# A hidden-layer ring in SBUF beside its PSUM ring, casts shared by ScalarE and VectorE, and one routing product moved between engines

### What is the reference?

```python
x = x + xattn(layernorm(x), ctx)                 # q, k, v, softmax, output projection
xt = layernorm(x).reshape(1024, 128)
logits = xt @ Wg; gates = softmax(logits)
idx1, idx2 = the two largest per token           # w1, w2: their gates, normalised
pos1, pos2 = place of the token in its expert's queue (cumsum of the masks); kept if < C = 512
h  = gelu(einsum('ecd,edf->ecf', xe, W1) + b1)   # xe: the tokens gathered by expert and place
ye = einsum('ecf,efd->ecd', h, W2) + b2
out = x + ye[idx1, pos1] * w1 * keep1 + ye[idx2, pos2] * w2 * keep2
```

### What does the change do?

Gelu's output goes to a new ring h_raw in SBUF, from which the high and low parts are made; up(n) waits for Gelu of step n - 4 alone, and Gelu for the low part of step n - 4. VectorE makes h_hi in every even step from unit 4 (step 16) on; before, it did so in the last step of units 8 to 10. VectorE makes row_parts[:, 0] itself. Its compare for spot_of moves from step 8 to a function of its own at step 9, and invert_choices from step 8 to step 9. ScalarE's xe_hi copy comes one step earlier, and GpSimd splits w1 of expert 5 ahead of its last norm2.

```diff
--- before.py
+++ after.py
@@ -178,6 +178,7 @@
         w2_lo = sb("w2_lo", [P, EXPERTS, HCH * EMB], f32r)
         h_hi = sb("h_hi", [P, RING, HALF], f32r)
         h_lo = sb("h_lo", [P, RING, HALF], f32r)
+        h_raw = sb("h_raw", [P, RING, HALF])
         xe_hi = sb("xe_hi", [P, 2, CAPACITY], f32r)
         xe_lo = sb("xe_lo", [P, 2, CAPACITY], f32r)
         y_sb = sb("y_sb", [P, Y_RING, HALF])
@@ -249,12 +250,13 @@
 
 
 
-        CHOICE_AT, SECOND_AT, SPOTS_AT, CHUNKS_AT, ROWS_AT, ROOT_AT, GATES_AT, KEPT_AT = 5, 6, 7, 8, 11, 12, 13, 14
-        TANH_AT, SQUARE_AT, PLACE_AT, INVERT_AT = 11, 13, 6, 8
+        CHOICE_AT, SECOND_AT, SPOTS_AT, CHUNKS_AT, MODS_AT, ROWS_AT, ROOT_AT, GATES_AT, KEPT_AT = \
+            5, 6, 7, 8, 9, 11, 12, 13, 14
+        TANH_AT, SQUARE_AT, PLACE_AT, INVERT_AT = 11, 13, 6, 9
         WARM_UP = 7
 
 
-        DVE_HIGH, DVE_HIGHS_FROM = HCH - 1, 8
+        DVE_HIGH, DVE_HIGHS_FROM = 0, 4
 
 
         def expert_of(m):
@@ -271,7 +273,7 @@
 
         SPARSE_UNITS = [m for m in range(UNITS) if sparse(m)]
         XE_TURN_AT = {HCH * m - 5: m for m in SPARSE_UNITS}
-        XE_HIGH_AT = {n + 3: m for n, m in XE_TURN_AT.items()}
+        XE_HIGH_AT = {n + 2: m for n, m in XE_TURN_AT.items()}
         XE_LOW_AT = {n + 3: m for n, m in XE_TURN_AT.items()}
         COPY_OUT_AT = {HCH * (m + 1) + 2: m for m in range(UNITS - 1)}
         TURN_AT = {max(KEPT_AT - 2 + 2 * m, HCH * (m + 1)): m for m in range(UNITS - 1)}
@@ -289,6 +291,14 @@
                     (TILES + 2, MIDDLE): [4], (TILES + 2, LAST): [5], (TILES + 3, FIRST): [6]}
         DRAIN_DOWN = {(TILES + 1, LAST): [0], (TILES + 2, MIDDLE): [1], (TILES + 2, LAST): [2],
                       (TILES + 3, MIDDLE): [3]}
+
+        def by_dve(n):
+
+            return n % 2 == DVE_HIGH and n >= HCH * DVE_HIGHS_FROM
+
+        def dve_highs(n):
+
+            return sum(map(by_dve, range(n + 1)))
 
         def drained(steps):
             return sum(map(len, steps.values()))
@@ -405,7 +415,7 @@
             link(nc.gpsimd.tensor_copy(place_bf[:], small_i[:]))
             nc.gpsimd.tensor_copy(spot[:], place_bf[:].unsqueeze(2).broadcast_to([P, P, CHOICES])).then_inc(spots_set, 1)
             link(nc.gpsimd.iota(small_i[:, 0:1], [[0, 1]], base=0, channel_multiplier=1))
-            link(nc.gpsimd.tensor_copy(token[:], small_i[:, 0:1]))
+            nc.gpsimd.tensor_copy(token[:], small_i[:, 0:1]).then_inc(tokens_set, 1)
             pool.wait_ge(consts_set, 1)
 
             def root(s):
@@ -504,14 +514,8 @@
             split_w2(4)
             norm2(5)
             norm2(6)
+            split_w1(5)
             norm2(7)
-            split_w1(5)
-
-            pool.wait_ge(chunks_done, 1)
-            flat3 = "p j n e -> p (j n e)"
-            nc.gpsimd.tensor_scalar(row_parts[:, 0].rearrange(flat3), in_chunk[:].rearrange(flat3), token[:, 0:1], 1.0,
-                                    ALU.mult, ALU.mult).then_inc(parts_done, 1)
-
             split_w2(5)
 
             def fetch_rows(i):
@@ -619,14 +623,16 @@
                 m, c, r = n // HCH, n % HCH, n % RING
                 act.wait_ge(up_done, n + 1)
                 at = expert_of(m) * HCH + c
-                nc.scalar.activation(score[:, r, :], score[:, r, :], ACT.Gelu,
+                if n >= RING:
+                    act.wait_ge(h_done, n - (RING - 1))
+                nc.scalar.activation(h_raw[:, r, :], score[:, r, :], ACT.Gelu,
                                      bias=B("b1")[:, at:at + 1]).then_inc(gelu_done, 1)
-                if c == DVE_HIGH and HCH * DVE_HIGHS_FROM <= n < STEPS - 1:
+                if by_dve(n):
                     return
                 act.wait_ge(gelu_done, n + 1)
                 if n >= RING:
                     act.wait_ge(down_done, n - (RING - 1))
-                nc.scalar.activation(h_hi[:, r, :], score[:, r, :], ACT.Copy).then_inc(h_hi_done, 1)
+                nc.scalar.activation(h_hi[:, r, :], h_raw[:, r, :], ACT.Copy).then_inc(h_hi_done, 1)
 
             def high_xe(m):
 
@@ -809,7 +815,7 @@
             def low(r, high_done, count):
 
                 dve.wait_ge(high_done, count)
-                nc.vector.tensor_tensor(h_lo[:, r, :], score[:, r, :], h_hi[:, r, :].bitcast(f32),
+                nc.vector.tensor_tensor(h_lo[:, r, :], h_raw[:, r, :], h_hi[:, r, :].bitcast(f32),
                                         ALU.subtract).then_inc(h_done, 1)
 
             for k in range(TILES + 4):
@@ -910,6 +916,8 @@
             def chunks_of_choices():
 
                 dve.wait_ge(ends_set, 3)
+                dve.wait_ge(tokens_set, 1)
+                flat3 = "p j n e -> p (j n e)"
                 at = r_pm[:].rearrange("p c (t e) -> p (c t) e", e=EXPERTS)[:, :, SPARSE_EXPERTS[0]:SPARSE_EXPERTS[-1] + 1]
                 link(nc.vector.tensor_tensor(
                     below[:, 1:], at.unsqueeze(1).broadcast_to([P, SLOT_CHUNKS, CHOICES, SPARSE]),
@@ -923,6 +931,11 @@
                                         row_base[:].unsqueeze(1).unsqueeze(3)
                                         .broadcast_to([P, SLOT_CHUNKS, CHOICES, SPARSE]), ALU.mult)\
                     .then_inc(parts_done, 1)
+                nc.vector.tensor_scalar(row_parts[:, 0].rearrange(flat3), in_chunk[:].rearrange(flat3), token[:, 0:1],
+                                        None, ALU.mult).then_inc(parts_done, 1)
+
+            def mods_of_choices():
+
                 dve.wait_ge(spots_set, 1)
                 nc.vector.tensor_tensor(spot_of, spot[:], r_mod[:].unsqueeze(1).broadcast_to([P, P, CHOICES]),
                                         ALU.is_equal).then_inc(spots_done, 1)
@@ -1011,20 +1024,18 @@
                         last.then_inc(out_ready, 1)
 
             routing = {CHOICE_AT: [shift_logits, first_choice], SECOND_AT: [second_choice_a, second_choice_b],
-                       SPOTS_AT: [spots_of_choices], CHUNKS_AT: [chunks_of_choices], ROOT_AT: [root_of_exp],
+                       SPOTS_AT: [spots_of_choices], CHUNKS_AT: [chunks_of_choices], MODS_AT: [mods_of_choices], ROOT_AT: [root_of_exp],
                        ROWS_AT: [rows_of_choices], GATES_AT: [gates_of_choices], KEPT_AT: [gates_within_capacity]}
             for n in range(drained(DRAIN_LOW), STEPS):
                 m, r = n // HCH, n % RING
-                if n % HCH == DVE_HIGH and HCH * DVE_HIGHS_FROM <= n < STEPS - 1:
+                if by_dve(n):
 
                     dve.wait_ge(gelu_done, n + 1)
                     dve.wait_ge(down_done, n - (RING - 1))
-                    nc.vector.tensor_copy(h_hi[:, r, :], score[:, r, :]).then_inc(h_hi_dve_done, 1)
-                    low(r, h_hi_dve_done, m - DVE_HIGHS_FROM + 1)
-                elif n >= HCH * DVE_HIGHS_FROM:
-                    low(r, h_hi_done, n + 1 - (m - DVE_HIGHS_FROM))
+                    nc.vector.tensor_copy(h_hi[:, r, :], h_raw[:, r, :]).then_inc(h_hi_dve_done, 1)
+                    low(r, h_hi_dve_done, dve_highs(n))
                 else:
-                    low(r, h_hi_done, n + 1)
+                    low(r, h_hi_done, n + 1 - dve_highs(n))
                 for step in routing.get(n, []):
                     step()
                 if n in COMBINE_AT:
@@ -1159,7 +1170,7 @@
                     if sparse(m):
                         pe.wait_ge(xe_done, sparse_index(m) + 1)
                 if n >= RING:
-                    pe.wait_ge(h_done, n - (RING - 1))
+                    pe.wait_ge(gelu_done, n - (RING - 1))
                 cc = slice(c * P, (c + 1) * P)
                 if sparse(m):
                     m_hi, m_lo = xe_hi[:, m % 2, :], xe_lo[:, m % 2, :]
```

### Where does the old version spend its time?

How to read it: one execution, slowest core, us unless ns; L and a number is a source line. 1 busy time by engine, 2 the same in 40 slices (tenths; PEclk the granted TensorE clock), 3 DMA queues, 4 the chain that set the end, 5 groups by cost and what they waited for, 6 DMA issues and landing times.

```text
span 145.5 us, 2960 instructions
## 1 busy us (share of the span) xinstructions
PE 126.6 (87%) x1053; PEld 97.0 (67%) x1053; DVE 104.5 (72%) x224; ACT 92.2 (63%) x173; POOL 96.3 (66%) x139
## 2 busy tenths in 40 slices
PE   6876779759999989999959989999999999999930
PEld 2345557648777767876757867878787877878710
DVE  1469886969999667739884896686565665758583
ACT  4254525324254388759925978787978879778950
POOL 8648999987788784260186777789947465572360
PEclk9999999999999999999987999999999999999996
DMA  4995002454223231112003223345001000000913
GB/s 114 243 344 177 0 7 89 135 145 125 55 94 105 82 103 46 36 41 72 0 0 90 50 48 52 51 50 27 0 0 50 18 17 25 8 9 15 271 47 99
DMA packets 15789, 10.69 MB, mean 73 GB/s; under 512 B 1456, under 2 KB 14384, under 8 KB 15776
## 3 DMA queue, kind: packets, MB, share of 16 engines
q1 hardware_dynamic: 14464, 8.67, 20.8%
q0 software_dynamic: 1024, 1.49, 6.9%
q10 hardware_dynamic: 288, 0.37, 1.0%
HBM read 7.39 MB, written 3.74 MB: 76 GB/s over the span
## 4 chain that ended last, share of the span: by engine, by line
PE 36%; POOL 21%; DVE 18%; issue 8%; DMA 3%; ACT 3%; POOLq 0%; DVEq 0%; SPq 0%
PE score L1046 6%; PE score L1048 5%; PE score L1047 5%; PE bank L1048 4%; PE bank L1046 4%; POOL w_lo L473 4%; PE bank L1047 4%; DVE shifted L770 3%; DVE h_lo L812 2%; PE bank L1285 2%; POOL shifted L553 2%; POOL xrow L488 2%; POOL w_hi L470 2%; DMA shifted<-mixed_rows 2%; DVE mx L759 2%
## 5 line engine op out<-in xcount | busy, mean ns | idle before, releaser
L812 DVE TENSOR_TENSOR h_lo<-score,h_hi 128x512 fp32r<-128x512 f32 x48 | 32.7, 687 | 19.0 <-ACT h_hi L629 18.7
L622 ACT ACTIVATE score<-score,pb 128x512 f32<-128x512 f32 x48 | 31.8, 662 | 13.7 <-PE score L1048 12.4
L608 ACT ACTIVATE probs<-bank 128x512 f32<-128x512 f32 x24 | 13.5, 596 | 23.6 <-PE bank L1117 23.6
L629 ACT ACTIVATE h_hi<-score 128x512 fp32r<-128x512 f32 x45 | 26.9, 598 | 1.4
L540 POOL DMA_INDIRECT mixed_rows<-xn,row_of x16 | 15.9, 992 | 10.1 <-DVE xn L973 6.4
L473 POOL TENSOR_TENSOR w_lo<-w_raw,w_hi 128x512 fp32r<-128x512 f32 x16 | 20.5, 1283 | 1.3
L1046 PE MATMUL bank<-h_hi,w_lo 128*128 128x512 f32 x48 | 19.5, 407 | 0.0
L1048 PE MATMUL bank<-h_hi,w_hi 128*128 128x512 f32 x48 | 19.1, 399 | 0.0
L1047 PE MATMUL bank<-h_lo,w_hi 128*128 128x512 f32 x48 | 19.0, 396 | 0.0
L1046 PE MATMUL score<-x_hi,w_lo 128*128 128x512 f32 x32 | 14.4, 451 | 0.0
L1117 PE MATMUL bank<-cst,shifted 128*128 128x128 f32 x96 | 13.5, 277 | 0.7 <-ACT probs L608 0.7
(11 more groups left out here) (165 smaller groups left out, 259.7 us busy)
## 6 DMA issues: line engine op xcount, KB each, us to landing
w_raw<-in_w SPq DMA_DIRECT2D x16, 256.0 KB, 2.9
x_rows<-xrow SPq DMA_DIRECT2D x17, 64.0 KB, 1.6
mixed_rows<-y_sb SPq DMA_DIRECT2D x4, 256.0 KB, 5.2
shifted<-mixed_rows SPq DMA_DIRECT2D x4, 256.0 KB, 3.7
X<-in_x SPq DMA_DIRECT2D x2, 256.0 KB, 4.3
mixed_rows<-xn,row_of POOLq DMA_INDIRECT x16, 2.2
out<-X SPq DMA_DIRECT2D x1, 256.0 KB, 2.3
out<-X SPq DMA_DIRECT2D x2, 128.0 KB, 1.8
```

The costliest lines, as they stand in the source:

```text
L622: nc.scalar.activation(score[:, r, :], score[:, r, :], ACT.Gelu, bias=B("b1")[:, at:at + 1]).then_inc(gelu_done, 1)
L629: nc.scalar.activation(h_hi[:, r, :], score[:, r, :], ACT.Copy).then_inc(h_hi_done, 1)
L812: nc.vector.tensor_tensor(h_lo[:, r, :], score[:, r, :], h_hi[:, r, :].bitcast(f32), ALU.subtract).then_inc(h_done, 1)
```

### How long did it take before?

| | before |
|---|---|
| median of 3 runs | 147.89 us (146.83 to 147.91) |
| profiled execution, its own time | 147.54 us |
| its span | 145.5 us |
| TensorE matmuls busy | 126.6 us, 87% of the span |
| VectorE / ScalarE / GpSimd busy | 104.5 / 92.2 / 96.3 us |
| mean granted TensorE clock | 0.981 |

### What happened to the run time?

The kernel now needs 3.2% more time.

| | before | after |
|---|---|---|
| median, measured side by side | 147.36 us (146.49 to 147.91) | 152.00 us (151.35 to 152.93) |
| profiled execution, its own time | 147.54 us | 151.55 us |
| its span | 145.5 us | 149.7 us |
| TensorE matmuls busy | 126.6 us | 126.5 us |
| VectorE / ScalarE / GpSimd busy | 104.5 / 92.2 / 96.3 us | 113.5 / 87.7 / 100.8 us |

The ratio of the times is 1.0325 (95% interval 1.0237 to 1.0413): the change makes the kernel 3.3% slower. Ratios and their intervals are estimated from the fast runs alone, and can differ by some tenths of a percent from the quotient of the medians. TensorE does the same work and waits longer for it. VectorE has 9.0 us more, GpSimd 4.5 us more.

A forecast was written before the change was run, and what follows sets the result against it. Around step 8 TensorE was the limit, waiting on a relay through VectorE and GpSimd. The hole's 3.8 us less 0.9 us remaining wait gave 2.9, of which 2.6 was kept: 145.3 us, range 143.6 to 147.0.

The forecast's parts named there:

- the rest should move little: Later stretch: TensorE full in most of it, tail moving with ScalarE's 0.68 us y copy; little change expected.
- a small help: Score banks: they come free at Gelu instead of at the low part; a small gain, no size given.
- its one way to a slower kernel: VectorE's two-SBUF-operand low part delays GpSimd's row transfers and the compare, so the clock falls: 149 us, slower chance 0.07.
- The routing term: Around step 8: VectorE making row_parts itself shortens TensorE's wait; 2.9 us estimated, 2.6 kept.
- the hole: TensorE's 1.57 us idle before sixteen small matmuls near step 8, with slow matmuls behind; worth about 3.8 us.
- The alternate casts: From unit 4 on, every second cast goes to VectorE, which has room; no cost given.

The follow-up runs named there:

- the routing part alone: Kernel before with only VectorE making row_parts[:, 0] and the compare and sixteen small matmuls in step 9: 144.97 us, ratio 0.9868.

### Why was the prediction wrong?

The prediction was 145.3 us, 1.4% faster; measured was a slowdown of 3.3%, 152.0 against 147.4 us.

**The main cause is one line of the schedule that the prediction never priced.** ScalarE's copy of xe_hi was moved from behind the y copy to one step ahead of it. ScalarE takes its work in the order of its program. The copy reaches the head of that order before TensorE has turned xe, and the next Gelu and the y copy wait behind it. TensorE then waits for the y copy, and VectorE's xe_lo comes late behind the Gelu's cast and low part. That one line put into the kernel before makes 151.4 us out of 146.7, ratio 1.031; taken out of the changed kernel it leaves 146.8 us, ratio 1.001. With Gelu in the score bank the changed kernel takes 149.4 us with the line and 143.7 without. In the trace of the changed kernel it is a wait of 0.45 us for the y copy and one of 0.60 us for xe_lo, which was 0.27 before, in a gathered unit; put into the kernel before, it stretches such a unit from 6.90 to 8.04 us. The step that failed is the sentence "the rest should move little": it held TensorE to be full in the later stretch, took that as slack for all that feeds it, and so put the moved copy at nothing. Full meant only that each copy came just in time. The trace of the kernel before had the rows to ask what an earlier xe_hi must wait for:

```profile
101.26 0.60 ACT L629 ACTIVATE h_hi<-score 128x512 fp32r<-128x512 f32 x1
101.93 0.66 ACT L622 ACTIVATE score<-score,pb 128x512 f32<-128x512 f32 x1
...
103.11 0.68 ACT L644 ACTIVATE y_sb<-bank,pb 128x512 f32<-128x512 f32 x1
103.69 0.60 ACT L636 ACTIVATE xe_hi<-bank 128x512 fp32r<-128x512 f32 x1
```

One step earlier the copy stands between the first two of these rows, at 101.9 us, but TensorE turned xe only at 102.41 us, in 0.6 us. The copy would have had to wait 1.1 us there, and in the changed kernel it waited 1.12 us at this place.

**The second cause, 2.6 to 3.1 us by the medians, is the collision of VectorE with GpSimd.** It comes with the new ring in SBUF, which the prediction's sum took for "a small help". The prediction named such a collision as its one way to a slower kernel, but looked for it at GpSimd's row transfers and at the compare, and gave the slower side 7 chances in 100. It came at GpSimd's splitting of weights into high and low parts. Beside it a low part from h_raw took 0.98 to 1.75 us in place of 0.69, a cast up to 1.54 where the same cast alone took 0.43, and GpSimd's subtraction 1.3 to 1.8 us. Of the sixteen row fetches in the changed kernel only two were stretched by more than 0.05 us, from 1.01 to 1.19 and 1.26 us, and the compare kept its 1.22 us. With Gelu written to the score bank the changed kernel took 149.4 us in place of 152.0; with the xe_hi copy also in its old place, 143.7 in place of 146.8. These two runs also put the old waits of Gelu and of the up product back; that the collision is what they take away is read from the durations in the traces. No run moved GpSimd's splits out of the way by themselves. A first part of the collision comes early: GpSimd's small operations in the second layernorm of the last tile took 0.55 and 0.98 us in place of 0.23 and 0.57 beside low parts, and with a weight split put ahead of them TensorE got the last x2 turn about 1.0 us later (64.28 against 63.26). With Gelu in the score bank, and the split still ahead, the turn was at 63.22 to 63.52, so the new order of GpSimd costs nothing by itself. Little of this first part lasts where the xe_hi copy is in its old place: gathered unit 6 starts there at 96.24 us with the ring in SBUF and at 96.05 without. The Trainium skill, GPSIMD Engine Reference, section "Key points", says that GpSimd shares its SBUF interfaces with VectorE and contends with VectorE instructions in a 2-port mode or with two SBUF inputs. The traces agree on each side: the low part with two SBUF inputs was slowed to as much as 1.75 us, and xe_lo, with one input in PSUM, stayed at 0.68 us next to it.

**The routing term was right in kind, and its size is not refuted.** The prediction priced the hole at 3.8 us: 1.57 idle, 1.6 lost to a lower clock, 0.6 because the small matmuls ran slowly. It expected 0.9 us of that to be left over, and kept 2.6 of the 2.9. With the routing part alone the kernel took 145.0 us where the kernel before took 147.4, ratio 0.987 (0.981 to 0.993): 2.4 us by the medians, 1.9 by the ratio, and the interval from 1.0 to 2.9 us holds the 2.6. Pieces of the sum were off on both sides, so that the total comes close is in part luck. The sixteen small matmuls take 1.18 us at the full clock too (granted clock 1.00), against 1.16 in the profile before, so the 0.6 us were not there. The 1.6 us behind the hole are not paid in every execution: in the trace of the kernel before with the xe_hi copy moved, which has the same hole of 1.57 us, the granted clock behind it was 1.00, and the 512-column matmuls start 0.32 and then 0.24 us apart. The profiled execution before, 147.54 us, had met the lower level (0.43 us apart, 1.2 GHz). The five executions of that kernel with a mean granted clock above 0.99 took 146.1 to 146.3 us; nineteen others, from 146.1 to 148.3 us, had a median of 147.4. What was left over was smaller than thought, 0.19 and 0.16 us of idle time against 0.9: among other things, VectorE's four operations up to the compare took 2.35 us and not 2.7, the token product 0.28 of them and not 0.43.

**The alternate casts** were put at nothing, on the ground that VectorE has room, and did no harm on balance. With the xe_hi copy in its old place the kernel stood at a ratio of 1.001 with them and at 1.005 with the few casts of before. They cannot be the cause either way. What they are worth with Gelu in the score bank was not run by itself. That kernel took 143.7 us, the routing part alone 145.0 us; the intervals of their ratios, 0.971 to 0.984 and 0.981 to 0.993, overlap. But the traces place a difference where the casts work: both start gathered unit 6 at 96.1 us, and from unit 7 to unit 8 the first takes 6.50 us (102.55 to 109.05) and the second 6.90 (103.00 to 109.90).

### What carries over to other kernels?

An operation moved earlier in an in-order engine's program helps only if its input is there by then; if not, all that stands behind it pays, and the price shows up on another engine as a wait for something that was never moved. Ask of each moved line what it waits for at its new place, and what queues behind it. Before operands move from PSUM to SBUF, list what GpSimd does in the same stretch: a VectorE operation with two SBUF operands that is no slower alone (0.69 us) took up to 1.75 us beside it. And a clock loss seen in one trace should be priced as a chance: look at the spread of the executions first.

### What did the runs show of the hardware?

- A VectorE cast of 128x512 float32 took 0.43 us from SBUF to SBUF and 0.69 us from PSUM, but 1.42 us from SBUF beside GpSimd's subtraction. In nine such slowed operations of three traces the end came 0.28 us (casts) or 0.54 to 0.56 us (low parts) after the end of the GpSimd operation beside them, as if one waited for the other and then ran. A subtraction took 0.69 us with both operands in SBUF as with one in PSUM. The Trainium skill, VectorE: DVE Perf Modes, section "The perf-mode tier table", has float32 copies in SBUF at twice the rate and tensor_tensor at the plain rate; the 0.43 and 0.69 us agree in kind.
- GpSimd's indirect DMA issues were lengthened too. A row fetch took 1.01 us alone, and 1.19 and 1.26 us beside low parts in the changed kernel; with the xe_hi copy back and the few casts of before the longest took 1.52 and 1.69 us. A scatter took 0.98 us alone, and at most 1.31 us in the changed kernel.
- ScalarE's copy of 128x512 took 598 ns from PSUM and 632 ns from SBUF, its Gelu 662 ns into PSUM and 686 ns into SBUF.
- TensorE's granted clock after the same gap of 1.57 us, with sixteen small matmuls behind it, fell to 1.2 GHz in the trace of the kernel before (0.50 from 75.4 to 77.0 us) and stayed at 2.4 GHz (1.00) in that of the kernel before with the xe_hi copy moved, which is the same program up to there.
